# One gathered row per node: a lane's first segment merged with its carried sum between two edge passes

## The chip, the cores and the metric

The kernel runs on one core of a Trainium2 chip. Times are microseconds of the device for one execution of the whole program. Where a median stands, it is over the runs shown; the trace and the profile page come from one further execution. The core's engines are named as in the profile: PE (TensorE), DVE (VectorE), ACT (ScalarE), POOL (GpSimd), SP (SyncE, which here issues DMAs).

## The reference

One block of a graph transformer over 6250 nodes of 256 features and 106250 edges (50000 pairs in both directions and a self loop per node), which are sorted by their destination. All is float32.

```
xn = layernorm(x)
x = x + gat(gat) + linear_attention(xn)          # L0_gnn + L0_mix
x = x + mixture_of_experts(layernorm(x))         # L0_ffn: 8 experts, 3 layers each

def gat_conv(x, W, attn_l, attn_r, src, dst, n_nodes):   # first 8 heads x 64, then 1 head x 256
    feat = (x @ W).reshape(n_nodes, H, D)
    e = leaky_relu(el[src] + er[dst], 0.2)
    m = segment_max(e, dst)
    ex = exp(e - m[dst])
    denom = segment_sum(ex, dst)
    out = segment_sum(ex / denom[dst] * feat[src], dst)
x = gat_conv(xn, W1, ...); x = elu(x); out = gat_conv(x, W2, ...)
```

Both graph layers are softmax-weighted sums over the edges that end in a node, so over a stretch ("segment") of neighbouring edges.

## The kernel before, in words

The program is a chain of stages that each engine passes in the same order, with a barrier between them: `node_pass` (layer norm, features of the first layer, to 165 us), `index_pass` (the edge lists and where each segment lies, to 310), `edge_pass` for the first layer with the linear attention (`Mixing`) beside it (to 1678), `hidden_pass` (elu and the features of the second layer, 1681 to 1925), `edge_pass` for the second layer with the experts (`Experts`) beside it (to the end).

**An edge pass.** The edges lie in Q = 13 blocks; a block has 128 lanes (partitions) of J = 64 edges that follow each other. A block is worked in PB = 4 parts n of G = 16 steps j (n runs over NB = 52, j over 16, step j takes one edge of each lane). Per step GpSimd gathers the 128 source rows by an indirect DMA into `e_rows` (L1349); it may do so as soon as VectorE is done with the step that had the place before (two parts of 16 steps are buffered in the first layer, three in the second). ScalarE weighs the rows with the edge's exponential (L1481), in the first layer VectorE does half of it for a whole part (L1427). `head` prepares the exponents of the next part, at step 12 (first layer) or 6 (second) of the part before. VectorE runs a segmented sum along the lane: `e_ring[j] = e_ring[j-1] * same + e_rows[j]` (L1458), a ring of two halves of eight steps. After each half SP stores it (`scratch_sums`, L1322), so that the last row of each segment is a finished sum with its denominator and its maximum ("row": sums of 512 or 256, then 8 or 1 denominators, then 8 or 1 maxima).

**Tails.** A segment can reach over several lanes and over blocks. At the end of a block, class `Tails` takes each lane's last row (`fin`), and with a scan over lanes on VectorE, an exponential on ScalarE and a product on TensorE works out what is carried into each lane (`tl`) and into the next block (`cr`, `cb`). It does so during the first part of the next block (`vector` at steps 3, 6, 8, 12 of L1217). SP stores `tl` as a table of its own, with one row more for the next block (`sync_out`, L1246, in SP's order ahead of the second half's store of that part).

A node's value is therefore in two rows: the sum where its segment ends (`scratch_sums`), and what was carried into the lane where that is (`scratch_tails_a`, `scratch_tails_b`). Three columns of an index tile tell, per node, where its starts are scattered, and the two rows.

**hidden_pass.** 52 groups of 121 nodes. GpSimd gathers both rows of a group (L1550), up to 12 groups ahead, and scatters the second layer's `er` (L1542). For four groups at a time `shares` joins two maxima, asks ScalarE for two exponentials and works out two factors; per group VectorE multiplies both rows and adds them:

```
for j in range(2):
    v = at[:, j, 0:512].rearrange("p (h e) -> p h e", h=8)
    last = nc.vector.tensor_tensor(v, v, broad(q[:, g % 2, i, j, :], L.dim), ALU.mult)
...
nc.vector.tensor_tensor(agg[:, b, :], at[:, 0, 0:512], at[:, 1, 0:512], ALU.add).then_inc(agg_ready, 1)
```

Then ScalarE and VectorE do the elu, TensorE turns the result (L1683), ScalarE copies it, TensorE multiplies it with the weights (L1675), ScalarE copies and stores it.

**Experts.** While the second layer's edges run, GpSimd gathers for each finished block g the rows of its nodes (`e_grow`, 4 groups of 121, two rows each, L1822), from part n = 4g + 8 on, one after each of the first eight row gathers. VectorE joins them in the third part of a block (`below` at step 3, `shares` at 7, four `join`), which waits for them; the experts' three layers follow on TensorE, with ScalarE taking the results of the first two (`keep`, L2025) and VectorE adding the third (L1878). Each step's place in a part is written out by hand in `vector`, `scalar`, `pool`, `tensor` and `sync`. TensorE's order is a fixed list of its own.

## Time and profile before

| what | us |
|---|---|
| median of 3 runs | 3573.76 (3570.53 to 3576.53) |
| the profiled execution | 3580.84 |
| its span in the trace | 3579.0 |

| engine | busy us | share |
|---|---|---|
| TensorE | 2172.3 | 61% |
| VectorE | 2343.1 | 65% |
| ScalarE | 1908.1 | 53% |
| GpSimd | 2166.8 | 61% |

The shares are means over stages with different limits; what a stage costs is read from its own stretch. GpSimd's busy time is that of its DMA instructions; the time between two of them isn't counted. "Remote" as releaser is an event that the profile can't name.

### The profile page before, as it was taken

To read this page: it belongs to the slowest core of one execution; us is meant where nothing else is said; L and a number is where in the kernel's file an instruction comes from. 1 tells how busy PE (TensorE), PEld (TensorE's weight loads), DVE (VectorE), ACT (ScalarE), POOL (GpSimd) and SP (SyncE) were. 2 spreads that over 40 slices of the span, in tenths; PEclk is the share of its full clock that TensorE was granted. 3 is DMA by queue.
4 is the path that set the end of the run, shared out by engine and by line. 5 is a ranking of instruction groups with operands and counts; after the bars stand their busy time and mean duration, and the time that the engine had idled before them with its cause. 6 is when DMAs were issued, how large, how long until landed. Compare 5 with 4: busy or idle time off the path is not lost. (4 is left out here: it accounts for less than half of the span.)

```text
span 3579.0 us, 33860 instructions
## 1 busy us (share of the span) xinstructions
PE 2172.3 (61%) x7289; PEld 1360.5 (38%) x7289; DVE 2343.1 (65%) x5584; ACT 1908.1 (53%) x6229; POOL 2166.8 (61%) x2067
## 2 busy tenths in 40 slices
PE   6700555554554444543663004878888888988999
PEld 5600333333333332322452002445454444544665
DVE  6872788987788888886784244555565555655732
ACT  3301878887777676775452233444554454544632
POOL 2337667766677676773775676666666666666300
PEclk9855666666656555655897557999898999989999
DMA  6414899998999999996554475555555555555410
GB/s 225 122 21 124 326 344 355 358 333 331 339 355 370 344 356 348 361 384 248 155 150 102 141 243 159 168 178 170 171 182 156 183 170 174 190 157 177 153 36 12
DMA packets 249058, 793.62 MB, mean 222 GB/s; under 512 B 72064, under 2 KB 120035, under 8 KB 222197
## 3 DMA queue, kind: packets, MB, share of 16 engines
q0 software_dynamic: 132448, 379.32, 34.2%
q1 hardware_dynamic: 86327, 391.15, 28.6%
q10 hardware_dynamic: 30078, 20.99, 2.4%
q8 instruction: 59, 0.97, 0.1%
q14 instruction: 146, 1.20, 0.1%
HBM read 414.03 MB, written 378.16 MB: 221 GB/s over the span
## 5 line engine op out<-in xcount | busy, mean ns | idle before, releaser
L1349 POOL DMA_INDIRECT e_rows<-scratch_table,k_src x1664 | 1736.6, 1044 | 841.5 <-issue 391.9
L1458 DVE SCALAR_TENSOR_TENSOR e_ring<-e_ring,k_same,e_rows 128x520 f32<-128x520 f32 (+1 forms) x1560 | 966.8, 620 | 487.3 <-ACT e_rows L1481 242.8
L1481 ACT ACTIVATE e_rows<-e_rows 128x64 f32<-128x64 f32 (+1 forms) x4160 | 1197.2, 371 | 49.4 <-issue 34.2
L2116 PE MATMUL e_p_y<-e_wfo,e_h 128*121 128x256 f32 x1664 | 409.1, 400 | 102.5 <-DVE e_y L1878 73.2
L2090 PE MATMUL e_p_a<-e_xt,e_wf 128*128 128x484 f32 x832 | 396.1, 622 | 63.8 <-ACT e_xt L2040 49.7
L2025 ACT ACTIVATE e_h<-e_p_a,e_shift,e_scale 128x484 f32<-128x484 f32 x208 | 153.5, 751 | 468.4 <-remote 256.2
L2116 PEld LDWEIGHTS e_p_y<-e_wfo,e_h 128*121 128x121 f32 x1664 | 318.9, 194 | 207.7 <-issue 89.5
L2102 PE MATMUL e_p_b<-e_h,e_wf 128*128 128x484 f32 x832 | 362.6, 579 | 3.6 <-issue 3.6
L1878 DVE SCALAR_TENSOR_TENSOR e_y<-e_p_y,e_w,e_y 121x256 f32<-121x256 f32 x416 | 180.9, 476 | 270.2 <-remote 144.5
L2090 PEld LDWEIGHTS e_p_a<-e_xt,e_wf 128*128 128x128 f32 x832 | 171.1, 209 | 237.6 <-issue 157.7
L971 PE MATMUL e_p_kv<-e_wkv,nd_feat 128*121 128x512 f32 x208 | 188.4, 1057 | 97.5 <-DVE nd_feat L876 66.6
L1427 DVE TENSOR_TENSOR e_rows<-e_rows,e_shared 128x4096 f32<-128x4096 f32 x52 | 229.7, 4417 | 26.4 <-issue 10.2
L2102 PEld LDWEIGHTS e_p_b<-e_h,e_wf 128*128 128x128 f32 x832 | 155.0, 192 | 173.5 <-issue 168.7
L1007 PE MATMUL e_p_q<-k_ident,e_low 121*128 121x121 f32 x104 | 32.7, 415 | 294.3 <-DVE e_low L902 278.0
L2025 ACT ACTIVATE e_h<-e_p_b,e_shift,e_scale 128x484 f32<-128x484 f32 x208 | 150.5, 748 | 109.2 <-PE e_p_b L2102 64.2
L985 PE MATMUL e_p_c<-e_vext,e_kphi 121*128 121x129 f32 x208 | 64.5, 405 | 176.2 <-ACT e_low L938 121.0
L1007 PEld LDWEIGHTS e_p_q<-k_ident,e_low 121*128 121x128 f32 x104 | 15.5, 205 | 299.5 <-DVE e_low L902 282.2
L1675 PE MATMUL hi_p_f<-hi_w,hi_ht 128*121 128x272 f32 x416 | 123.8, 449 | 0.3 <-issue 0.2
L1123 PE MATMUL e_p_x<-k_ident,e_fin 128*8 128x128 f32 (+1 forms) x26 | 8.3, 320 | 190.0 <-issue 163.5
L971 PEld LDWEIGHTS e_p_kv<-e_wkv,nd_feat 128*121 128x121 f32 x208 | 58.2, 310 | 165.8 <-issue 89.6
L985 PEld LDWEIGHTS e_p_c<-e_vext,e_kphi 121*128 121x128 f32 x208 | 46.3, 275 | 184.9 <-ACT e_low L938 128.2
L218 POOL DMA_INDIRECT na_found<-in_dst,na_piece x52 | 54.8, 1054 | 96.5 <-DVE na_piece L270 96.5
(405 smaller groups left out, 3556.6 us busy)
## 6 DMA issues: line engine op xcount, KB each, us to landing
scratch_sums<-e_ring SPq DMA_DIRECT2D x104, 2112.0 KB
scratch_sums<-e_ring SPq DMA_DIRECT2D x104, 1032.0 KB
e_rows<-scratch_table,k_src POOLq DMA_INDIRECT x1664
scratch_table<-na_frow ACTq DMA_DIRECT2D x52, 245.8 KB
scratch_table<-hi_frow ACTq DMA_DIRECT2D x52, 124.8 KB
na_x<-in_x SPq DMA_DIRECT2D x13, 484.0 KB
e_wkv<-in_x SPq DMA_DIRECT2D x52, 121.0 KB
scratch_res<-e_wkv SPq DMA_DIRECT2D x52, 121.0 KB
```

The costliest lines, as they stand in the source:

```text
L971: nc.tensor.matmul(self.p_kv[0:BK, :], self.k.feat[:, t, kt, :], self.wkv[:, kt, :], start=kt == 0, stop=kt == 1)
L985: last = nc.tensor.matmul(self.p_c[:, m * (P + 1):(m + 1) * (P + 1)], part[0:BK, m * P:(m + 1) * P], self.vext[:, m, :], start=False, stop ...
L1349: nc.gpsimd.indirect_dma_start(out=rows[:, n % B, g, :], out_offset=None, in_=table, in_offset=bass.IndirectOffsetOnAxis(ap=k.src[:, n * G ...
L1427: c(nc.vector.tensor_tensor(v, v, broad(share(b)[:, AH:H, 1:G1].rearrange("p h j -> p j h"), dim), ALU.mult))
L1458: nc.vector.scalar_tensor_tensor(ring[:, i, j - c0, 0:W + H], prev, k.same[:, n * G + j:n * G + j + 1], rows[:, rb, j, 0:W + H], ALU.mult, ...
L1481: last = nc.scalar.activation(rows[:, rb, j, at], rows[:, rb, j, at], ACT.Copy, scale=rows[:, rb, j, W + h:W + h + 1])
L1675: last = nc.tensor.matmul(p_f[b][0:BK, 0:D + 16], ht[:, b, kt, :], w2[:, kt, :], start=kt == 0, stop=kt == 3)
L1878: last = nc.vector.scalar_tensor_tensor(y, self.p_y[bank][0:BK, i % 2 * D:(i % 2 + 1) * D], self.w[:, i, e:e + 1], y, ALU.mult, ALU.add)
L2025: self.nc.scalar.activation(h[:, e % 2, mt, :], p[mt][:, 0:GN], ACT.Relu, bias=self.shift[:, layer, 2 * e + mt:2 * e + mt + 1], scale=self ...
L2090: last = nc.tensor.matmul(self.p_a[mt][:, 0:GN], self.wf1[:, e, kt, mt * P:(mt + 1) * P], self.xt[:, kt, :], start=kt == 0, stop=kt == 1)
L2102: last = nc.tensor.matmul(self.p_b[mt][:, 0:GN], self.wf2[:, e, kt, mt * P:(mt + 1) * P], self.h1[:, e % 2, kt, :], start=kt == 0, stop=kt ...
L2116: last = nc.tensor.matmul(self.p_y[bank][0:BK, i * D:(i + 1) * D], self.h2[:, e % 2, kt, v:v + BK], self.wfo[:, e, kt, :], start=kt == 0, ...
```

## The change

A lane's first segment that ends in a block is the only one that something can be carried into. After the change GpSimd gathers, per block and lane, the row in which that segment ends into a buffer of its own (`head`), VectorE merges it with the carried sum `tl` (a common maximum, an exponential on ScalarE, two multiplies and an add), and SP stores the 128 merged rows behind the block's own rows (RP = CAP + P rows per block). A node's index then points at one row: a merged one, or one of the block's. The place of the first segment's end (`k.slot`) is worked out in `index_pass`.

```diff
+    def gather(self, pool, q):
+        pool.wait_ge(self.stored[0], 16 * PB * (q + 1))
+        pool.wait_ge(self.stored[1], 16 * PB * (q + 1))
+        wait(pool, self.merged, q)
+        self.nc.gpsimd.indirect_dma_start(out=self.head[:, :], out_offset=None, in_=self.sums[0:q * RP + CAP, :],
+                                          in_offset=bass.IndirectOffsetOnAxis(ap=self.k.slot[:, q:q + 1], axis=0)
+                                          ).then_inc(self.slot_in, 16)
+
+    def pool(self, pool, n, j):
+        if n % PB == 2 and n >= PB and j == 4:
+            self.gather(pool, n // PB - 1)
+
+    def vector_top(self, dve, q):
+        dve.wait_ge(self.slot_in, 16 * (q + 1))
+        dve.wait_ge(self.fixed, 16 * (q + 1))
+        nc.vector.tensor_tensor(self.gm[:, :], self.tl[:, L.max:L.row], self.head[:, L.max:L.row], ALU.max).then_inc(self.top_step, 1)
+        dve.wait_ge(self.top_step, q + 1)
+        nc.vector.tensor_tensor(self.dd[:, 0, :], self.tl[:, L.max:L.row], self.gm[:, :], ALU.subtract)
+        nc.vector.tensor_tensor(self.dd[:, 1, :], self.head[:, L.max:L.row], self.gm[:, :], ALU.subtract).then_inc(self.merge_asked, 1)
...
+    def vector_merge(self, dve, q, part):
+        if part < 2:
+            row = (self.tl, self.head)[part]
+            dve.wait_ge(self.merge_exp, q + 1)
+            v = row[:, 0:W].rearrange("p (h e) -> p h e", h=H)
+            c(nc.vector.tensor_tensor(v, v, broad(self.ss[:, part, :], L.dim), ALU.mult))
+            c(nc.vector.tensor_tensor(row[:, W:W + H], row[:, W:W + H], self.ss[:, part, :], ALU.mult))
+        else:
+            c.done()
+            nc.vector.tensor_copy(self.tl[:, L.max:L.row], self.gm[:, :])
+            nc.vector.tensor_tensor(self.tl[:, 0:W + H], self.tl[:, 0:W + H], self.head[:, 0:W + H], ALU.add).then_inc(self.merged, 1)
...
+        if at == G + 9:
+            self.vector_top(dve, q)
+        if at in (G + 12, G + 13, G + 14):
+            self.vector_merge(dve, q, at - G - 12)
...
+    def sync_fix(self, sp, q):
+        sp.wait_ge(self.ready, q + 1)
+        sp.dma_start(self.tl[P - 1:P, :], self.cb[P - 1:P, :]).then_inc(self.fixed, 16)
     def sync_out(self, sp, q):
-        sp.wait_ge(self.ready, q + 1)
-        sp.wait_ge(self.out, 16 * (2 * q + 2))
-        sp.dma_start(self.tails[1 + q * TR:1 + q * TR + P, :], self.tl[:, :]).then_inc(self.out, 16)
-        if q < Q - 1:
-            sp.dma_start(self.tails[(q + 2) * TR:(q + 2) * TR + 1, :], self.cr[P - 1:P, :]).then_inc(self.out, 16)
+        sp.wait_ge(self.merged, q + 1)
+        sp.dma_start(self.sums[q * RP + CAP:(q + 1) * RP, :], self.tl[:, :]).then_inc(self.out, 16)
...
                     if i == 1 and n % PB == 0 and n:
+                        tails.sync_fix(sp, n // PB - 1)
+                    if i == 1 and n % PB == 1 and n >= PB:
                         tails.sync_out(sp, n // PB - 1)
...
-                nc.vector.tensor_tensor(agg[:, b, :], at[:, 0, 0:512], at[:, 1, 0:512], ALU.add).then_inc(agg_ready, 1)
+                nc.vector.tensor_tensor(agg[:, b, :].rearrange(by_head, h=8), rows[:, n % HB, 0:512].rearrange(by_head, h=8),
+                                        broad(rec[:, g % 2, i, :], L.dim), ALU.mult).then_inc(agg_ready, 1)
...
-        if i == 0 and j == 0:
-            pool.wait_ge(self.stored[0], 16 * PB * (g + 1))
-            pool.wait_ge(self.stored[1], 16 * PB * (g + 1))
-            pool.wait_ge(self.tails.out, self.tails.outs(g))
+        if i == 0:
+            pool.wait_ge(self.tails.out, 16 * (g + 1))
...
-        nc.vector.tensor_tensor(y, self.rows[:, i, 1, 0:D], y, ALU.add).then_inc(self.joined, 1)
+        nc.vector.scalar_tensor_tensor(y, self.rows[:, i, 0:D], self.rec[:, i:i + 1], y, ALU.mult, ALU.add).then_inc(self.joined, 1)
```

At the end of the first edge pass the last block's gather, `vector_top`, the exponential and the three merges follow directly on the tail chain; in the second pass they stand in the parts behind the loop.

In the hidden pass, GpSimd's order before (`hi_rows` are the nodes' rows, `nd_er` what is scattered):

```order
L1550 DMA hi_rows<-scratch_sums,k_index 121x528
L1550 DMA hi_rows<-scratch_tails_a,k_index 121x528
L1542 DMA scratch_starts_b<-nd_er,k_index 106496x1
L1550 DMA hi_rows<-scratch_sums,k_index 121x528
L1550 DMA hi_rows<-scratch_tails_a,k_index 121x528
```

and with the change:

```order
L1617 DMA scratch_starts_b<-nd_er,k_index 106496x1
L1624 DMA hi_rows<-scratch_rows_a,k_index 121x528
L1617 DMA scratch_starts_b<-nd_er,k_index 106496x1
L1624 DMA hi_rows<-scratch_rows_a,k_index 121x528
L1617 DMA scratch_starts_b<-nd_er,k_index 106496x1
```

A group has two indirect DMAs instead of three.

In the first edge pass, VectorE's order in the second part of a block, from the end of `head` to the next part's L1427 (`e_d` is what `head` gives), before:

```order
L1418 TENSOR_TENSOR e_d<-e_eext,e_mext 128x8x16
L1458 SCALAR_TENSOR_TENSOR e_ring<-e_ring,k_same,e_rows 128x520
L876 SCALAR_TENSOR_TENSOR nd_feat<-e_p_q,e_low 128x242
L1458 SCALAR_TENSOR_TENSOR e_ring<-e_ring,k_same,e_rows 128x520 x3
L1427 TENSOR_TENSOR e_rows<-e_rows,e_shared 128x16x256
```

and with the change (`e_head` is the gathered row):

```order
L1497 TENSOR_TENSOR e_d<-e_eext,e_mext 128x8x16
L1322 TENSOR_TENSOR e_tl<-e_tl,e_ss 128x512
L1323 TENSOR_TENSOR e_tl<-e_tl,e_ss 128x8
L1537 SCALAR_TENSOR_TENSOR e_ring<-e_ring,k_same,e_rows 128x520
L1322 TENSOR_TENSOR e_head<-e_head,e_ss 128x512
L1323 TENSOR_TENSOR e_head<-e_head,e_ss 128x8
L908 SCALAR_TENSOR_TENSOR nd_feat<-e_p_q,e_low 128x242
L1537 SCALAR_TENSOR_TENSOR e_ring<-e_ring,k_same,e_rows 128x520
L1326 COPY e_tl<-e_gm 128x8
L1327 TENSOR_TENSOR e_tl<-e_tl,e_head 128x520
L1537 SCALAR_TENSOR_TENSOR e_ring<-e_ring,k_same,e_rows 128x520 x2
L1506 TENSOR_TENSOR e_rows<-e_rows,e_shared 128x16x256
```

Six operations stand between the ring steps, all behind `head`; the maximum and the two differences stand ahead of it, at step 9.

In the second edge pass, GpSimd's order before, from one block's result gathers (`e_grow`) to the next ones:

```order
L1822 DMA e_grow<-scratch_tails_b,e_index 121x258
L1349 DMA e_rows<-scratch_table,k_src 128x264
L1822 DMA e_grow<-scratch_sums,e_index 121x258
L1349 DMA e_rows<-scratch_table,k_src 128x264
L1822 DMA e_grow<-scratch_tails_b,e_index 121x258
L1349 DMA e_rows<-scratch_table,k_src 128x264 x16
L1334 DMA e_er<-scratch_er,k_dst 128x8
L1349 DMA e_rows<-scratch_table,k_src 128x264 x41
L1822 DMA e_grow<-scratch_sums,e_index 121x258
```

and with the change:

```order
L1864 DMA e_grow<-scratch_rows_b,e_index 121x258
L1427 DMA e_rows<-scratch_table,k_src 128x264
L1864 DMA e_grow<-scratch_rows_b,e_index 121x258
L1427 DMA e_rows<-scratch_table,k_src 128x264 x20
L1412 DMA e_er<-scratch_er,k_dst 128x8
L1427 DMA e_rows<-scratch_table,k_src 128x264 x13
L1292 DMA e_head<-scratch_rows_b,k_slot 128x258
L1427 DMA e_rows<-scratch_table,k_src 128x264 x28
L1864 DMA e_grow<-scratch_rows_b,e_index 121x258
```

Four result gathers for eight, each followed by one row gather, and the new gather 28 row gathers ahead of the next four.

## Rows read from the trace of the kernel before

**Rows 1.** The page: span, and busy time of each engine with its share.

```profile
span 3579.0 us, 33860 instructions
...
PE 2172.3 (61%) x7289; PEld 1360.5 (38%) x7289; DVE 2343.1 (65%) x5584; ACT 1908.1 (53%) x6229; POOL 2166.8 (61%) x2067
```

**Rows 2.** Stretches (us, busy us of each engine, PEclk, DMA share, GB/s).

```profile
310.00:1678.00 1368.00, 682.98 (x2106) 439.25 (x2106) 1121.67 (x1987) 1007.09 (x4055) 932.90 (x844) 0.61 0.92 342
1681.00:1925.00 244.00, 150.93 (x624) 108.69 (x624) 176.85 (x357) 110.19 (x273) 177.51 (x156) 0.84 0.53 141
...
2108.00:3336.00 1228.00, 969.47 (x3004) 562.07 (x3005) 684.38 (x2087) 590.25 (x1339) 791.50 (x803) 0.88 0.56 174
3336.00:3420.00 84.00, 84.00 (x290) 51.01 (x289) 55.96 (x162) 49.64 (x108) 12.48 (x13) 1.00 0.35 123
```

**Rows 3.** Hidden pass by line (busy us, mean ns | idle before); then L1614 alone.

```profile
L1675 PE MATMUL hi_p_f<-hi_w,hi_ht 128*121 128x272 f32 x416 | 123.8, 449 | 0.3 <-issue 0.2
...
L1542 POOL DMA_INDIRECT scratch_starts_b<-nd_er,k_index x52 | 60.0, 1154 | 29.9 <-issue 15.1 <-ACT nd_er L1639 14.7
L1550 POOL DMA_INDIRECT hi_rows<-scratch_sums,k_index x52 | 59.2, 1139 | 67.9 <-issue 67.9
...
L1683 PE MATMUL hi_p_t<-k_ident,hi_hid 121*128 121x121 f32 x208 | 37.5, 310 | 91.4 <-DVE hi_hid L1601 58.1 <-issue 33.2
...
L1614 DVE TENSOR_TENSOR hi_agg<-hi_rows x52: 691/692/717, 1700.1 to 1910.3; 121x512 f32<-121x512 f32 x52
```

**Rows 4.** SP's tail stores, L1249: first and last start, in us.

```profile
L1249 SPq DMA_DIRECT2D scratch_tails_a<-e_tl x13: 319/342/343, 475.6 to 1677.5; - x13
L1249 SPq DMA_DIRECT2D scratch_tails_b<-e_tl x13: 319/320/320, 2108.4 to 3419.6; - x13
```

**Rows 5.** Waits of the second edge pass: us in total, times, longest.

```profile
ACT e_h L2025 <- remote: 291.3, 36, 17.8
```

**Rows 6.** Timeline in one round's second part: start, us, idle before; ScalarE, then GpSimd.

```profile
2475.51 0.75 ACT L2025 ACTIVATE e_h<-e_p_a,e_shift,e_scale 128x484 f32<-128x484 f32 x1 [17.70 <-remote]
...
2470.37 1.03 POOL L1822 DMA_INDIRECT e_grow<-scratch_tails_b,e_index  x1 [0.30 <-issue]
2471.71 0.95 POOL L1349 DMA_INDIRECT e_rows<-scratch_table,k_src  x1 [0.30 <-issue]
```

**Rows 7.** First edge pass, VectorE's groups, 400 to 1610 (48 parts).

```profile
L1458 DVE SCALAR_TENSOR_TENSOR e_ring<-e_ring,k_same,e_rows 128x520 f32<-128x520 f32 x709 | 536.1, 756 | 128.7 <-ACT e_rows L1481 59.3 <-DMA na_x<-in_x 17.5 <-issue 6.5
...
L1192 DVE TENSOR_TENSOR e_cr<-e_tl,e_ts 128x520 f32<-128x520 f32 x12 | 8.4, 700 | 0.4
L1164 DVE TENSOR_TENSOR e_ts<-e_fin,e_ss 128x512 f32<-128x512 f32 x12 | 8.4, 697 | 0.0
...
L1166 DVE TENSOR_TENSOR e_ts<-e_fin,e_ss 128x8 f32<-128x8 f32 x12 | 1.9, 158 | 0.0
```

**Rows 8.** First edge pass, two parts of a block, columns as in rows 2.

```profile
676.00:698.00 22.00, 15.71 (x47) 9.79 (x46) 20.21 (x31) 19.78 (x81) 16.51 (x15) 0.67 0.99 370
698.00:723.00 25.00, 14.60 (x47) 9.20 (x46) 20.31 (x39) 20.17 (x82) 19.52 (x19) 0.69 1.01 390
```

**Rows 9.** First pass's end: SP; DMA rate in 0.75 us slices from 1655.

```profile
1669.42 0.34 SPq L1322 DMA_DIRECT2D scratch_sums<-e_ring  x1
...
1681.17 0.38 SPq L1533 DMA_DIRECT2D hi_w<-in_w  x1
...
GB/s 0 0 0 0 0 0 0 382 481 383 360 360 541 518 23 0 61 104 0 0 360 360 563 518 360 360 360 0 0 0 0 344 17 0 0 11 72 322 358 211
```

**Rows 10.** Second edge pass, VectorE's groups by line.

```profile
L1878 DVE SCALAR_TENSOR_TENSOR e_y<-e_p_y,e_w,e_y 121x256 f32<-121x256 f32 x320 | 139.0, 476 | 163.1 <-remote 139.6 <-issue 16.7 <-PE e_p_y L2116 6.5
L1922 DVE TENSOR_TENSOR e_grow<-e_grow,e_gq 121x512 f32<-121x512 f32 x44 | 30.3, 688 | 4.3 <-DVE e_gq L1915 3.0 <-issue 1.2
...
L1926 DVE TENSOR_TENSOR e_y<-e_grow,e_y 121x256 f32<-121x256 f32 x44 | 18.8, 427 | 5.7 <-issue 1.9 <-DVE e_grow L1922 1.8
```

**Rows 11.** Index pass, 222 to 310: GpSimd's scatters.

```profile
L412 POOL DMA_INDIRECT scratch_starts<-nd_er,k_index x52 | 57.7, 1109 | 74.1 <-DVE at_ones L712 58.5 <-issue 15.6
```

More of the change, by code:

```diff
@@ L627, in _ @@
             c(V.tensor_copy(vals[:, 3, :], own_len[:, :]))
+            c(V.tensor_tensor(vals[:, 4, :], own_len[:, :], small, ALU.mult))
             c.done()
-            for i in range(4):
+            for i in range(5):
                 c(V.tensor_tensor(mk[:, i % 2, :, :], turn[:, :, :], across(vals[:, i, :]), ALU.mult))
@@ L711, in _ @@
+            c(V.tensor_copy(k.has[:, :], p_r[0:BK, 2 * NB:3 * NB]))
             c.done()
@@ L784, in _ @@
             pe.wait_ge(turn_asked, 1)
-            for i in range(4):
+            for i in range(3):
                 last = nc.tensor.transpose(p_r[0:BK, i * NB:(i + 1) * NB], place[:, i, :], k.ident[0:NB, 0:NB])
@@ L1064, in pool_last @@
     def pool_last(self, pool):
-        pass
+        self.tails.gather(pool, Q - 1)
     def vector_last(self, dve):
@@ L1071, in vector_last @@
         self.tails.vector_join(dve, Q - 1)
+        self.tails.vector_top(dve, Q - 1)
+        for part in range(3):
+            self.tails.vector_merge(dve, Q - 1, part)
     def scalar_first(self, act):
@@ L1156, in scalar_exp @@
         act.wait_ge(self.exp_asked, q + 1)
-        wait(act, self.ready, q)
+        wait(act, self.merged, q)
         self.nc.scalar.activation(self.ss[:, :, :], self.dd[:, :, :], ACT.Exp).then_inc(self.exp_done, 1)
@@ L1180, in vector_join @@
         c.base, c.n = q * 6, 1
-        dve.wait_ge(self.out, 16 * (2 * q + 2))
+        wait(dve, self.out, 16 * q)
         c(nc.vector.tensor_tensor(self.tl[:, 0:W].rearrange("p (h e) -> p h e", h=H),
@@ L1308, in _ @@
             sp.dma_start(er[:, 1, :, :].rearrange("p j h -> p (j h)"), starts_by_lane[:, 1, :]).then_inc(er_in[1], 16)
-            out = sums.rearrange("(q p j) r -> q p j r", p=P, q=Q)
+            out = [sums[q * RP:q * RP + CAP, :].rearrange("(p j) r -> p j r", p=P) for q in range(Q)]
             work.sync_first(sp)
-            tails.sync_none(sp)
             for n in range(NB):
@@ L1548, in _ @@
                 wait(pool, agg_ready, n - HB + 1)
-                for i, (at, src) in enumerate([(1, a["sums1"]), (2, k.tails1)]):
-                    nc.gpsimd.indirect_dma_start(out=rows[:, b, i, :], out_offset=None, in_=src,
-                                                 in_offset=bass.IndirectOffsetOnAxis(ap=k.index[:, at, n:n + 1], axis=0)
-                                                 ).then_inc(rows_in[b], 16)
+                nc.gpsimd.indirect_dma_start(out=rows[:, b, :], out_offset=None, in_=k.sums1,
+                                             in_offset=bass.IndirectOffsetOnAxis(ap=k.index[:, 1, n:n + 1], axis=0)
+                                             ).then_inc(rows_in[b], 16)
                 if n >= HB:
@@ L1650, in _ @@
                 nc.scalar.activation(ex[:, b, :], neg[:, b, :], ACT.Exp).then_inc(ex_ready, 1)
-                if i == 2 and g < Q - 1:
-                    exponents(g + 1)
                 if n >= 1:
@@ L1820, in gather @@
                 pool.wait_ge(self.ordered, 1)
-        src = self.k.tails2[0:1 + (g + 1) * TR, :] if j else self.a["sums2"][0:(g + 1) * CAP, :]
-        nc.gpsimd.indirect_dma_start(out=self.rows[:, i, j, :], out_offset=None, in_=src,
+        nc.gpsimd.indirect_dma_start(out=self.rows[:, i, :], out_offset=None, in_=self.k.sums2[0:(g + 1) * RP, :],
                                      in_offset=bass.IndirectOffsetOnAxis(
-                                         ap=self.index[:, 1 + j, g * KB + i:g * KB + i + 1], axis=0)
+                                         ap=self.index[:, 1, g * KB + i:g * KB + i + 1], axis=0)
                                      ).then_inc(self.rows_in[i], 16)
     def pool(self, pool, n, j):
-        if n % PB == 0 and n >= 2 * PB and j < 2 * KB:
-            self.gather(pool, n // PB - 2, j // 2, j % 2)
+        if n % PB == 0 and n >= 2 * PB and j < KB:
+            self.gather(pool, n // PB - 2, j)
     def pool_last(self, pool):
-        for g in (Q - 2, Q - 1):
-            for i in range(KB):
-                for j in range(2):
-                    self.gather(pool, g, i, j)
+        for i in range(KB):
+            self.gather(pool, Q - 2, i)
+        self.tails.gather(pool, Q - 1)
+        for i in range(KB):
+            self.gather(pool, Q - 1, i)
     def vector_first(self, dve):
@@ L1994, in vector @@
         if kq == 2:
-            if j == 3:
-                self.below(dve, g)
             if j == 7:
```

222 lines of the change are left out of this document (102 added, 120 removed).

## Prediction, made before the changed kernel ran

> **What bounds the kernel now.** I read the page first [rows 1]: no engine is busy for more than 65% of the span, so there is no single bound and each stage is read by itself. The table of stretches [rows 2] shows four that the change touches. In the first edge pass (310 to 1678) VectorE is busy for 1122 of 1368 us and the DMA engines for 0.92 of the time; TensorE is half idle. In the hidden pass (1681 to 1925) GpSimd is full: its 156 indirect DMAs take 177.5 / 156 = 1.14 us each, and 0.30 us of issue goes ahead of each, as in the run of [rows 6], so 156 x (1.138 + 0.30) = 224 of 244 us. TensorE, next, has 123.8 + 37.5 = 161 us there [rows 3]. In the second edge pass (2108 to 3336) eleven rounds of four blocks take 1228 us, 111.6 each; the twelfth, for which all rows are already in, takes 84 us with TensorE busy without a break [rows 2, 4]. So 28 us of each round are not TensorE's work. The waits of that pass [rows 5] say where ScalarE sits: 291 us for something that the profile can't name, ahead of TensorE's first- and second-layer results. One such place [rows 6]: ScalarE stands for 17.7 us and takes `e_p_a` at 2475.51, just after GpSimd's unbroken run of gathers ended at 2472.66. From 3420 on TensorE alone sets the pace.
>
> **The hidden pass.** Each of 52 nodes loses one of its two gathers: 1.14 + 0.30 = 1.44 us of GpSimd, 75 us in all, which leaves 2.88 us per node. VectorE loses a multiply, the add and most of `shares`, ScalarE the exponents; both were below GpSimd. The next bound is TensorE with 161 / 52 = 3.10 us per node at the mixed clock (0.84 in the mean) that it had. Nodes now begin from 1700.1 to 1910.3 [rows 3], 51 steps of 4.12 us. I take 3.25, a little over TensorE's own work, since between its two steps it waits on ScalarE's copy: 210 - 51 x 3.25 = 44 us, and 3 us because the first `shares` needs four gathers instead of eight and no round trip to ScalarE. Together -47. Bounds: GpSimd's 2.88 us gives -66; a TensorE that stays at 1.2 GHz for more of the time (3.6 us a node) gives -27.
>
> **The merge in the first edge pass.** For each of 13 blocks VectorE gets a maximum, two differences, two small multiplies and a copy (all of eight columns, 0.16 us), two multiplies of 128 x 512 (0.70) and an add of 128 x 520 (0.70), by the same operations in [rows 7]: 6 x 0.16 + 3 x 0.70 = 3.1 us, of which 2.6 come after `head` of the next block. Twelve fall into the loop: 37 us if nothing hides them. In the block where they are put (the second of four, 676 to 698) VectorE is busy for 20.2 of 22 us [rows 8], so they lie on its path. In the block behind it it is busy for 20.3 of 25 us while the DMA engines are at 1.01, and over 48 blocks it stands 129 us ahead of ring steps, 59 of them for ScalarE [rows 7]; some of a delay is given back there. I take three quarters: +28. Bounds: all of it, +37, and +5 if the waits of the next blocks swallow it. ScalarE's added exponential of 16 columns lies beside VectorE's ring steps.
>
> **What waits for the new gather there.** GpSimd's gather of block q stands four row gathers into the block of rows numbered 4q+6 and waits for the stores of block q. With two row buffers GpSimd comes there when VectorE is four of sixteen steps behind block q, 6 us of a block of 25, when the last 2.1 MB store is just out. The same store at the pass's end had the DMA engines to itself and took 6 us [rows 9]; under full load I take twice that, so GpSimd stands for 6 us, to 12 us into the block. Its other twelve row gathers (1.3 us each) are out 16 us later, at 28, and `head` wants them at step 12 of the next block, at 44: the wait is hidden by 16 us less the landing, and I put it at 0. With that cover gone it is 6 us a round. SP holds the merged rows' store until step 14, and behind it the load of an input tile that isn't due for a block: 0.
>
> **The end of the first edge pass** has no cover. The last store goes out at 1669.42 and the DMA engines are idle again from about 1675 [rows 9], so the last gather lands by about 1679, in the shadow of the tail chain that ends at 1677.5. Behind that now come the one-row copy into `tl` (some 2 us, as the small tail store there, out at 1677.5 [rows 4] and moved by 1679.8), the merge (3.1 us and an exponential) and only then the store, where before the store alone stood ahead of the hidden pass's first load at 1681.17: 5 to 7 us more, +6. One rule speaks against the change here. The Trainium skill ("DMA: Bandwidth & Descriptors", section "Anatomy of one DMA — SWDGE (gpsimd) path") gives every such DMA a fixed cost of about 2 us beside its bytes at 436 GB/s. An estimate by that page is 2.6 us for the 270 KB gather, so that a gather on the chain would make the end +9.
>
> **The second edge pass.** Per round GpSimd issues 70 indirect DMAs for 73 (four result gathers for eight, and one new one): 3 x 1.33 [rows 6] = 4.0 us less. VectorE loses 4 x (0.69 + 2 x 0.44 - 0.48) = 4.3 us of joins [rows 10] and five small steps, 0.8, and gets the merge at half width, 6 x 0.16 + 3 x 0.43 = 2.2. So -2.9 us, on an engine busy for 684 of 1228 us. Neither is the bound; what counts is the 28 us of late releases. If these go with GpSimd's issues, 3 of 73 take 1.2 us a round from them, and VectorE adds little: -1.5 x 11 = -16. Two new waits stand against it, both on GpSimd with row gathers queued behind. The one for the stores of block q comes three blocks ahead of VectorE: some 25 us, with rows of two more blocks in store, 0. The one for the merged rows stands ahead of the four result gathers. The merged rows go out at step 14 of the second block; four result gathers with row gathers between are 4 x 1.33 + 3 x 1.25 = 9.1 us [rows 6], and 2 to 3 us of landing on either side make 14 to 15. `shares` asks nine steps later, 9/16 x 28 = 15.8. It just fits: 0, with up to +6 a round at the far end. The gain's far end: the run that ends at 2472.66 loses its eight interleaved result gathers, 8 x 1.33 = 10.6 us a round, -117 in all. Behind 3420 the last join has a round of TensorE's own to hide in: 0, at most +5.
>
> **Ahead of all this** the index pass gets some ten operations of 128 x 832 (about 1 us each) beside GpSimd's 52 scatters of 1.11 + 0.30 us, 73 us [rows 11], which cover them; uncovered they would cost 10. One more masked sum ahead of the scatters has no cover: +1.
>
> **Sum.** -47 + 28 + 6 - 16 + 1 = -28. The profiled execution took 3580.84 us (span 3579.0 [rows 1] and 1.84 around it), 7.1 over the median of 3573.76. So 3552.8 by the profile's measure, and 3546 as a median.
>
> **The rivals.** (1) Clear signals: in the second edge pass GpSimd now stands still at places where releases were late, and the long run is gone. For it: the release three microseconds after a run's end, and the 84 us of a round without row gathers. Against: GpSimd runs without a break through the hidden pass too, where nodes still come at GpSimd's own pace; and a GpSimd that stood has a backlog, so another long run comes later. It gives 3546 - (117 - 16) = 3445.
>
> (2) Slower: GpSimd's wait for the stores in the first edge pass. The place is the row gathers queued behind the new one, the price 6 us a round, 12 x 6 = 72, giving 3618. It decides from the point where the stores and the postponed gathers land more than 16 us late. For it: the DMA engines stand at 0.99 and 1.01 in just the two blocks [rows 8] that have to take the postponed gathers. Against: in those blocks VectorE is still busy for 20 us of 22 and 25.
>
> (3) Late result rows in the second edge pass: `shares` waits 6 us a round, 11 x 6 = 66, giving 3612. For it: a margin of one microsecond. Against: `shares` and the joins get 5 us shorter just there.
>
> (4) The merge is swallowed by waits: +5 for +28, giving 3523. For it: the 59 us for ScalarE. Against: the full block in which it lies.
>
> **How the numbers follow.** Chances: the forecast 0.38, (1) 0.15, (2) 0.2, (3) 0.1, (4) 0.13, none of them 0.04. The likeliest case's own range is 3520 to 3570 (hidden pass 27 to 66, merge 5 to 37). The whole range goes from a part of (1), 3470, to (2), 3620; outside are most of (1) and the rest, 0.18. A measurement of this kernel tells about 0.2%, 7 us, from no change. Faster: 0.33 of the first case, (1) and (4), 0.61. Within 0.2%: the rest of the first case and none of them, 0.09. Slower: (2) and (3), 0.30.
>
> **What would show it.** Hidden pass: some 197 us for 244, and gaps on GpSimd that wait for something. First edge pass: rounds of 102 to 103 us for 100 in the mean [rows 4], idle time ahead of ring steps shrunk; if rows are late, `head` waits for a DMA. Its end: merge operations for 5 to 7 us behind the tail chain. Second edge pass: rounds near 110 us; under (1) the unnamed waits of ScalarE fall from 291 us by a third or more; under (3) a wait for a DMA stands ahead of the reciprocal in `shares`. The prediction is wrong if the second edge pass moves by more than 40 us either way: there I know where the time is lost and not why.

## The result, and the profile after

The changed kernel took 3736.73 us as a median of 9 runs (3722.88 to 3749.16), the kernel before 3574.59 over 10. The ratio is 1.0458 with a 95% interval of 1.0437 to 1.048: slower by 4.6%, where 3546 was forecast. The page, as in [rows 1]:

```profile
span 3734.0 us, 33634 instructions
...
PE 2187.3 (59%) x7292; PEld 1357.9 (36%) x7292; DVE 2253.8 (60%) x5492; ACT 1914.0 (51%) x6229; POOL 2077.4 (56%) x1989
```

VectorE and GpSimd each do 89 us less and the span is 155 us longer, so what they gained is waiting (TensorE's busy time grew by 15 us, ScalarE's by 6). The stretches say where, with the columns of [rows 2]: first edge pass, hidden pass, and eleven rounds and then one of the second edge pass.

```profile
310.00:1694.00 1384.00, 682.28 (x2106) 436.87 (x2106) 1150.98 (x2104) 1014.04 (x4068) 952.03 (x859) 0.61 0.92 341
1694.00:1878.00 184.00, 134.26 (x624) 97.78 (x624) 99.05 (x189) 106.42 (x261) 117.13 (x105) 0.88 0.47 115
...
2038.00:3490.00 1452.00, 1005.09 (x3026) 575.45 (x3026) 645.94 (x2047) 594.88 (x1344) 766.38 (x788) 0.81 0.46 146
3490.00:3574.50 84.50, 79.91 (x265) 47.47 (x265) 51.96 (x158) 50.33 (x109) 9.76 (x10) 0.95 0.33 118
```

By SP's marks in both traces (the tail copies and stores, the first load of the hidden pass, GpSimd's first gather of the second pass) the 155 us add up:

| stretch | before | after | difference | forecast |
|---|---|---|---|---|
| to the first tail in the first edge pass | 475.6 | 478.5 | +3.0 | +1 |
| from there to VectorE's last ring step | 1193.1 | 1197.2 | +4.1 | +28 |
| from there to the hidden pass's first load | 12.5 | 18.8 | +6.3 | +6 |
| hidden pass, to GpSimd's next stage | 250.5 | 183.4 | -67.0 | -47 |
| second edge pass, to its first tail | 176.8 | 160.7 | -16.1 | 0 |
| its twelve rounds | 1311.2 | 1535.9 | +224.7 | -16 |
| behind the last tail | 159.4 | 159.4 | 0 | 0 |

The -16.1 ahead of the second pass's first tail is not the change's doing: run 1 below, which up to there does what the kernel before does, has 160.8 us in that stretch. The 3 us to the first tail of the first pass are no finding either; run 1 has 466.0 there.

**First edge pass.** VectorE's groups from 400 to 1610, as in [rows 7]; the same stretch and the same columns:

```profile
L1537 DVE SCALAR_TENSOR_TENSOR e_ring<-e_ring,k_same,e_rows 128x520 f32<-128x520 f32 x706 | 533.5, 756 | 104.1 <-ACT e_rows L1560 28.1 <-DMA na_x<-in_x 25.7 <-issue 5.2
...
L1327 DVE TENSOR_TENSOR e_tl<-e_tl,e_head 128x520 f32<-128x520 f32 x11 | 7.6, 690 | 0.0
L1322 DVE TENSOR_TENSOR e_tl<-e_tl,e_ss 128x512 f32<-128x512 f32 x11 | 7.5, 685 | 0.0
```

The merge's operations cost what was said (0.69 us), but the idle time ahead of ring steps fell from 128.7 to 104.1 us, and the part for ScalarE from 59 to 28: most of the merge lies in waits. At the pass's end, VectorE, GpSimd and SP (three timelines, start and duration):

```profile
1687.32 0.17 DVE L1304 TENSOR_TENSOR e_gm<-e_tl,e_head 128x8 f32<-128x8 f32 x1 [2.76 <-DMA e_tl<-e_cb]
...
1683.62 0.94 POOL L1292 DMA_INDIRECT e_head<-scratch_rows_a,k_slot  x1 [49.52 <-issue]
...
1684.58 0.51 SPq L1286 DMA_DIRECT2D e_tl<-e_cb  x1
1690.33 0.34 SPq L1331 DMA_DIRECT2D scratch_rows_a<-e_tl  x1
1694.48 0.39 SPq L1608 DMA_DIRECT2D hi_w<-in_w  x1
```

The one-row copy holds VectorE for 2.8 us, the merge follows for 3.0, and then the store: +6.3 as forecast. The Trainium skill ("DMA: Bandwidth & Descriptors", section "Anatomy of one DMA — SWDGE (gpsimd) path") has about 2 us fixed for a DMA on GpSimd's path, and 2.6 us is an estimate by it for this gather. Here VectorE began 3.7 us behind the gather's issue and 2.7 us behind that of the copy, which SP issues. The copy is the wait that ended last, so the gather wasn't on the chain; issued only 1 us ahead of the copy, it missed it by little.

**Hidden pass.** Groups by line, then the nodes' multiply alone, as in [rows 3]:

```profile
L1624 POOL DMA_INDIRECT hi_rows<-scratch_rows_a,k_index x52 | 59.8, 1150 | 26.2 <-issue 13.7 <-POOLq L113 10.7 <-DVE hi_agg L1669 1.8
L1617 POOL DMA_INDIRECT scratch_starts_b<-nd_er,k_index x52 | 57.2, 1101 | 40.2 <-ACT nd_er L1690 25.2 <-issue 15.0
...
L1669 DVE TENSOR_TENSOR hi_agg<-hi_rows,hi_rec x52: 671/686/743, 1708.1 to 1856.3; 121x512 f32<-121x512 f32 x52
```

51 steps in 148.2 us are 2.91 us a node: 1.15 + 1.10 us of GpSimd's two DMAs and twice 0.30 of issue are 2.85. GpSimd is still the bound; TensorE came down with it, to 134 us from 151 in the stretch, at a mean granted clock of 0.88 for 0.84.

**Second edge pass.** Waits from 2100 to 3300, as in [rows 5]:

```profile
ACT e_h L2047 <- remote: 491.7, 41, 34.4
DVE e_y L1921 <- remote: 207.2, 19, 18.3
POOL e_grow L1864 <- issue: 140.2, 36, 19.6
POOL e_head L1292 <- issue: 138.4, 9, 17.1
...
DVE e_grec L1941 <- DMA e_grow<-scratch_rows_b,e_index: 39.0, 8, 5.1
```

GpSimd now stands twice a round for some 15 us: ahead of the new gather, which in the program waits for the stores, and ahead of the result gathers, which wait for the merged rows (the profile names no releaser). Rows are hardly late for that: VectorE waits 39 us for result rows, 4 a round, and for no row gather. What grew are the waits without a name, from 291 to 492 us for ScalarE and from 140 to 207 for VectorE. TensorE's granted clock fell too, from 0.88 to 0.81 in the eleven rounds, but its busy time rose there by 36 us only, of 224 that the rounds grew. One place of a round, GpSimd, then VectorE, ScalarE and TensorE:

```profile
2447.73 0.95 POOL L1427 DMA_INDIRECT e_rows<-scratch_table,k_src  x1 [0.30 <-issue]
2463.51 1.26 POOL L1864 DMA_INDIRECT e_grow<-scratch_rows_b,e_index  x1 [14.83 <-issue]
...
2511.20 0.95 POOL L1427 DMA_INDIRECT e_rows<-scratch_table,k_src  x1 [0.30 <-issue]
2517.28 0.95 POOL L1427 DMA_INDIRECT e_rows<-scratch_table,k_src  x1 [5.13 <-DVE e_ring L1537]
...
2497.54 0.87 DVE L1921 SCALAR_TENSOR_TENSOR e_y<-e_p_y,e_w,e_y 121x256 f32<-121x256 f32 x2 [10.07 <-issue]
...
2515.74 0.88 DVE L1921 SCALAR_TENSOR_TENSOR e_y<-e_p_y,e_w,e_y 121x256 f32<-121x256 f32 x2 [16.94 <-remote]
...
2517.19 1.48 ACT L2047 ACTIVATE e_h<-e_p_a,e_shift,e_scale 128x484 f32<-128x484 f32 x2 [33.20 <-remote]
...
2480.18 3.62 PE L2134 MATMUL e_p_y<-e_wfo,e_h 128*121 128x256 f32 x16
...
2483.63 3.41 PE L2108 MATMUL e_p_a<-e_xt,e_wf 128*128 128x484 f32 x8
```

GpSimd stands for 14.8 us, then issues 38 gathers in 48.6 us without a break. TensorE is done with `e_p_y` at 2483.80 and with `e_p_a` at 2487.04, but only 4 to 5 us behind the run do VectorE (for the second half of `e_p_y`) and ScalarE (for `e_p_a`) begin on them, some 30 us late. It is the picture of [rows 6], with a longer run ahead of it. The end of the run is not what lets every result through: VectorE got the first half of the same `e_p_y` at 2497.54, some 14 us late and in the middle of the run.

### The profile page after: what moved, and what is told of

It is laid out like the page before. It is cut to its first block and busy times, and to the rows that moved or that the text cites. A ratio compares the mean times of both kernels' runs of the same rounds, so it can differ in the third digit from the quotient of the medians.

```text
span 3734.0 us, 33634 instructions
## 1 busy us (share of the span) xinstructions
PE 2187.3 (59%) x7292; PEld 1357.9 (36%) x7292; DVE 2253.8 (60%) x5492; ACT 1914.0 (51%) x6229; POOL 2077.4 (56%) x1989
## 5 line engine op out<-in xcount | busy, mean ns | idle before, releaser
L1427 POOL DMA_INDIRECT e_rows<-scratch_table,k_src x1664 | 1730.5, 1040 | 770.3 <-issue 409.7
L2108 PE MATMUL e_p_a<-e_xt,e_wf 128*128 128x484 f32 x832 | 382.0, 590 | 64.5 <-issue 62.3
L2120 PE MATMUL e_p_b<-e_h,e_wf 128*128 128x484 f32 x832 | 393.5, 619 | 30.2 <-ACT e_h L2047 23.7
L2120 PEld LDWEIGHTS e_p_b<-e_h,e_wf 128*128 128x128 f32 x832 | 166.0, 208 | 225.5 <-issue 216.1
L2108 PEld LDWEIGHTS e_p_a<-e_xt,e_wf 128*128 128x128 f32 x832 | 159.9, 194 | 224.1 <-issue 213.0
L1864 POOL DMA_INDIRECT e_grow<-scratch_rows_b,e_index x52 | 56.0, 1076 | 210.9 <-issue 160.7
L1292 POOL DMA_INDIRECT e_head<-scratch_rows_b,k_slot x13 | 12.5, 962 | 216.9 <-issue 210.6
L1723 PE MATMUL hi_p_f<-hi_w,hi_ht 128*121 128x272 f32 x416 | 111.1, 413 | 0.0
```

The source lines that it names most:

```text
L1427: nc.gpsimd.indirect_dma_start(out=rows[:, n % B, g, :], out_offset=None, in_=table, in_offset=bass.IndirectOffsetOnAxis(ap=k.src[:, n * G ...
L1723: last = nc.tensor.matmul(p_f[b][0:BK, 0:D + 16], ht[:, b, kt, :], w2[:, kt, :], start=kt == 0, stop=kt == 3)
L2108: last = nc.tensor.matmul(self.p_a[mt][:, 0:GN], self.wf1[:, e, kt, mt * P:(mt + 1) * P], self.xt[:, kt, :], start=kt == 0, stop=kt == 1)
L2120: last = nc.tensor.matmul(self.p_b[mt][:, 0:GN], self.wf2[:, e, kt, mt * P:(mt + 1) * P], self.h1[:, e % 2, kt, :], start=kt == 0, stop=kt ...
```

## The experiments

**Theory of the long run:** GpSimd that stands gets a backlog, since VectorE frees buffers meanwhile; it works it off in one unbroken run, and while such a run lasts TensorE's results reach ScalarE and VectorE late. **Rivals:** rows that come late through the waits; or the added steps of the merge. A round means the mean of the twelve rounds between the tails; unnamed waits are ScalarE's for first- and second-layer results, 2100 to 3300. The runs from the fifth on were on three other chips, on which the kernel before took 3619 (5 to 8), 3624 (9 to 11) and 3632 us (12), so only ratios compare; the changed kernel itself was not run there.

| run | ratio to before (95%) | round, us | unnamed waits, us |
|---|---|---|---|
| before | 1 | 109.3 | 291 |
| the change | 1.0458 (1.0437 to 1.048) | 128.0 | 492 |
| 1, before, one wait added | 1.0287 (1.0231 to 1.0344) | 118.1 | 409 |
| 2, both gathers later | 0.972 (0.9665 to 0.9775) | 105.3 | 388 |
| 3, the change with pauses | 0.995 (0.9928 to 0.9973) | 112.1 | 0 |
| 4, before with pauses | 1.0238 (1.0165 to 1.0311) | 118.3 | 26 |
| 5, first rows' gather later | 1.0046 (1.0021 to 1.0072) | 117.7 | 470 |
| 6, result gathers later | 0.9958 (0.9928 to 0.9988) | 116.3 | 485 |
| 7, at most eight under way | 1.0263 (1.0196 to 1.0329) | 125.1 | 479 |
| 8, both later, pause after 16 | 0.9709 (0.9646 to 0.9772) | 108.8 | 371 |
| 9, both later again | 0.9698 (0.9664 to 0.9732) | 106.5 | 385 |
| 10, both later, short pauses | 0.9649 (0.961 to 0.9687) | 105.5 | 387 |
| 11, both later, fills | 0.96 (0.9552 to 0.9647) | 105.7 | 341 |
| 12, as 11, shares later | 0.9575 (0.9538 to 0.9611) | 106.7 | 276 |

**1. The kernel before with one wait.** Nothing else of the change is in it.

```diff
                     wait(pool, summed, (n - B) * G + g + 1)
+                    if L is L2 and n % PB == 2 and n >= PB and g == 5:
+                        pool.wait_ge(stored[0], 16 * (n - 2))
+                        pool.wait_ge(stored[1], 16 * (n - 2))
```

> The kernel before, with one wait added and nothing else: in the second edge pass GpSimd waits, five row gathers into the part numbered 4q+6, until block q's stores have landed, as the changed kernel does there; there is no new gather, no merge, and the nodes keep their two rows. Theory of the long run (GpSimd that has stood works off a backlog in one unbroken run, and while that runs TensorE's results reach ScalarE and VectorE late): a round grows from 109 us by about half of the 19 us that the change cost, so 3574 becomes 3650 to 3700. Theory of late rows (the waits cost because rows then arrive too late for VectorE): there are two more parts in the buffers, so nothing, 3565 to 3590. Theory of the merge (the added steps on VectorE, ScalarE and SP cost it): nothing, 3565 to 3590.

Its waits from 2100 to 3300, of ScalarE and of GpSimd for a DMA:

```profile
ACT e_h L2028 <- remote: 408.6, 54, 28.7
...
POOL e_rows L1352 <- DMA na_x<-in_x: 4.6, 1, 4.6
```

and of VectorE for gathered rows, both of them ahead of 2200:

```profile
DVE e_gm L1901 <- DMA e_grow<-scratch_tails_b,e_index: 25.0, 1, 25.0
DVE e_z L1402 <- DMA e_rows<-scratch_table,k_src: 6.4, 1, 6.4
```

One stand in its timeline:

```profile
2433.60 0.94 POOL L1352 DMA_INDIRECT e_rows<-scratch_table,k_src  x1 [13.45 <-DVE e_ring L1461]
```

Slower by 2.9%, within the range set for the long run, and GpSimd's stand of 13.4 us is followed by runs of 23 and 29 gathers. (The releaser named is the last one that the profile saw; VectorE's step had long been done.) No merge is there, and rows come late twice, by 31 us of the 106 that the twelve rounds grew, and not once from 2200 on: that falls on the long run's side.

**2. Both gathers later.** They stand where what they wait for has landed; the work is the change's.

```diff
-        if n % PB == 2 and n >= PB and j == 4:
+        late = self.L is L2
+        if n % PB == (3 if late else 2) and n >= PB and j == (12 if late else 4):
             self.gather(pool, n // PB - 1)
...
-        if n % PB == 0 and n >= 2 * PB and j < KB:
-            self.gather(pool, n // PB - 2, j)
+        if n % PB == 1 and n >= 2 * PB and 2 <= j < 2 + KB:
+            self.gather(pool, n // PB - 2, j - 2)
...
-            if j == 7:
+            if j == 9:
                 self.shares(dve, g)
-            if j in (7, 10, 11, 13):
-                self.join(dve, g, (7, 10, 11, 13).index(j))
+            if j in (9, 11, 12, 13):
+                self.join(dve, g, (9, 11, 12, 13).index(j))
```

> The changed kernel with two gathers of the second edge pass put later in GpSimd's order, so that what they wait for has landed: the gather of the lanes' first rows one part and eight steps later, the four result gathers one part and two steps later, with shares two steps later and the joins at steps 9, 11, 12, 13. The work is the same. Long run: no standing, no long run, a round of 105 to 112 us instead of 128, 3490 to 3550 in all. Late rows: shares now waits for the result rows a few us a round, the rest comes back, 3520 to 3600. Merge: the steps are all still there, 3700 to 3750.

```profile
ACT e_h L2048 <- remote: 387.8, 48, 20.4
DVE e_grec L1942 <- DMA e_grow<-scratch_rows_b,e_index: 61.4, 9, 11.5
...
POOL e_head L1292 <- issue: 3.4, 11, 0.3
```

Of its waits in the same stretch: the new gather has only its 0.3 us of issue ahead, the longest unnamed wait fell from 34 to 20 us, and the kernel is 2.8% faster than before (3476 us, a little under the 3490 set as the least; the round is in its range). The merge's steps are all there, so they don't cost the time. Result rows do come late now, 61 us in all, the price of the later place.

**3 and 4. Pauses.** After each eighth row gather of the second pass GpSimd waits for that gather's landing; in the change, and in the kernel before.

```diff
                                                  ).then_inc(rows_in[n % B], 16)
+                    if L is L2 and g % 8 == 7:
+                        pool.wait_ge(rows_in[n % B], 16 * (n // B * G + g + 1))
```

> The changed kernel; in the second edge pass GpSimd waits after every eighth row gather until that gather's rows have landed, some 2 us, eight times a round. No run is then longer than some 12 gathers. Long run, if the break is what lets TensorE's results through: a round falls from 128 us to 110 to 118, 3560 to 3640. Long run, if the whole backlog has to be worked off first: 16 us of GpSimd's time more a round, 3740 to 3850. Late rows: later by the pauses, 3740 to 3850. Merge: 3720 to 3760.

> The kernel before with the same pauses of GpSimd after every eighth row gather of the second edge pass. Long run, if the break lets the results through: the 25 us that a round has over TensorE's 84 shrink, by up to 10 us a round, 3450 to 3550. Long run, if the backlog counts: between no change and 60 us slower, 3570 to 3640. Late rows and merge: GpSimd has some 18 us a round to spare, so no change, 3560 to 3590.

The change with pauses, waits from 2100 to 3300:

```profile
ACT e_h L2049 <- PE e_p_a L2110: 302.3, 110, 20.3
POOL e_rows L1427 <- DMA e_rows<-scratch_table,k_src: 206.5, 70, 6.8
DVE e_z L1480 <- DMA e_rows<-scratch_table,k_src: 329.2, 43, 17.2
DVE e_grec L1943 <- DMA e_grow<-scratch_rows_b,e_index: 123.0, 11, 11.3
```

and the kernel before with them:

```profile
POOL e_rows L1349 <- DMA e_rows<-scratch_table,k_src: 206.5, 57, 7.4
DVE e_gm L1900 <- DMA e_grow<-scratch_tails_b,e_index: 373.8, 10, 43.3
...
ACT e_h L2027 <- remote: 26.2, 7, 5.5
```

The unnamed waits are gone, all 492 us in the one and all but 26 of 291 in the other; ScalarE now waits for a TensorE that has just finished. That is the sharpest evidence for the theory. But each pause costs 3.0 us and more, 207 us in 1200, and GpSimd is the bound: 70 gathers of 1.27 us and eight pauses are 113 us, the round that the one shows. Rows do come late now: in the change VectorE waits 329 us for row gathers, in the kernel before 374 us for result rows, 37 a round. So the change gains 4.9% by the pauses and the kernel before, with 73 gathers, loses 2.4%. Its 3673 us lie outside all three ranges that I had set, since I had put a pause at 2 us and GpSimd's spare time at 18.

**5 and 6. One gather each.** The first rows' gather alone (first part of the diff of 2), and the result gathers alone (the rest).

> The changed kernel with only the gather of the lanes' first rows put one part and eight steps later in the second edge pass; the four result gathers stay where they wait for the merged rows. Long run: one of the two stands of some 15 us a round goes, and with it one of the two long runs (24 gathers), but the longer one (37 gathers) stays: a round of 115 to 122 us instead of 128, 3580 to 3670. Merge: no change, 3720 to 3760.

> The changed kernel with only the four result gathers put one part and two steps later (with shares and the joins behind them); the gather of the first rows stays where it waits for the stores. Long run: the stand ahead of the 37 gathers goes, the one ahead of the 24 stays, as in the kernel before with one wait added: a round of 112 to 120 us, 3550 to 3650. Merge: no change, 3720 to 3760.

GpSimd's waits, first of 5, then of 6:

```profile
POOL e_grow L1865 <- issue: 173.6, 37, 20.7
...
POOL e_head L1292 <- issue: 3.1, 10, 0.3
```

```profile
POOL e_head L1292 <- issue: 141.2, 10, 17.6
...
POOL e_grow L1864 <- issue: 13.4, 44, 0.3
```

Each stand that is left is as long as before, and the runs behind it too (35 and 38 gathers in 5, 22 in 6). Against the change's 1.0458, removing one gives 4.1%, the other 5.0%, both 7.4%. Against run 2, with neither, the stand ahead of the result gathers alone (run 5) costs 3.3% and the one ahead of the first rows' gather alone (run 6) 2.4%: the two together do more harm than their sum.

**7. At most eight under way.** The row gathers count on four semaphores a part; after each fourth GpSimd waits for the four ahead of these.

```diff
-        rows_in = s.sems("rows_in", B)
+        QN = 4 if L is L2 else 1
+        rows_in = s.sems("rows_in", B * QN)
...
-                                                 ).then_inc(rows_in[n % B], 16)
+                                                 ).then_inc(rows_in[n % B * QN + g * QN // G], 16)
+                    if QN > 1 and g % 4 == 3 and n * G + g > 4:
+                        m, f = (n, g // 4 - 1) if g > 4 else (n - 1, 3)
+                        pool.wait_ge(rows_in[m % B * QN + f], (m // B + 1) * 64)
...
```

> The changed kernel; the row gathers of the second edge pass count on four semaphores for each part, and after each fourth GpSimd waits until the four gathers ahead of these have landed. So no more than eight row gathers are under way, and GpSimd stands only when they pile up. If what holds TensorE's results back is the pile of gathers under way, the unnamed waits of ScalarE (584 us) fall by more than half and a round from 128 us to 105 to 115, 3480 to 3600. If it is GpSimd's issuing without a break, whatever has landed, the wait is always met already and nothing changes: 3700 to 3770.

```profile
ACT e_h L2052 <- remote: 478.6, 33, 34.9
```

The unnamed waits stay, with the longest at 34.9 us, and the runs are 38 long as before. GpSimd never waits for the four, so no more than eight were under way anyhow, and a bigger pile isn't what it takes; these land in time, run or no run. Smaller piles were not tried by this. That the ratio is 1.9% better than the change's isn't explained; the expectation of no change (3700 and more) missed by that.

**8, 10, 11. How long and what kind of break.** All on the kernel of run 2, beside which run 9 is that kernel again, on the chip of runs 10 and 11. The diffs show what is added to it, and of 10 and 11 not the new semaphores and the buffer.

Run 8, a full pause after every sixteenth gather:

```diff
+                    if L is L2 and g == G - 1:
+                        pool.wait_ge(rows_in[n % B], 16 * (n // B * G + g + 1))
```

Run 10, after every eighth a wait for the sixth of these eight:

```diff
+                    if QN > 1 and g % 8 == 7:
+                        pool.wait_ge(rows_in[n % B * QN + g // 8 * 2], (n // B + 1) * 16 * 6)
```

Run 11, after every eighth a fill of a buffer that nobody reads:

```diff
+                    if L is L2 and g % 8 == 7:
+                        wait(pool, idled, n * 2 + g // 8)
+                        nc.gpsimd.memset(idle[:, :], 0.0).then_inc(idled, 1)
```

> The kernel of the run in which both gathers were put later, with one pause of GpSimd for each part of the second edge pass: after the sixteenth row gather it waits until that one has landed, some 3 us, four times a round. If a break every sixteen gathers is enough to let TensorE's results through: the unnamed waits of ScalarE fall from 388 us to below 150, and a round from 106 us to 98 to 103, 3410 to 3450. If GpSimd's time counts more: 12 us more a round at the worst, 3480 to 3600.

> The kernel with both gathers put later once more, unchanged, as the measure for the two others on the same chip: 0.966 to 0.978 of the kernel before.

> Both gathers later, and after every eighth row gather of the second edge pass GpSimd waits until the sixth of these eight has landed, which ought to be a stand of about 0.5 to 1.5 us instead of 3. If so short a break lets TensorE's results through: ScalarE's unnamed waits fall from 388 us below 100 and a round from 106 us to 95 to 102, 0.94 to 0.962 of the kernel before. If it takes a longer break: the waits stay above 250 us and the round at 104 to 110, 0.968 to 0.985.

> Both gathers later, and after every eighth row gather of the second edge pass GpSimd fills a tile of 128 x 1664 that nobody reads, 1.5 us by the one such fill of the kernel before; it doesn't stand, but for that time it issues no gather. If it is enough that no gather is issued: ScalarE's unnamed waits fall from 388 us below 100, the round is GpSimd's 90 + 12 us, 100 to 104, 0.955 to 0.97 of the kernel before. If GpSimd has to stand: the waits stay above 250 us and the round grows to 106 to 115, 0.972 to 0.995.

ScalarE's unnamed waits in 8, 10 and 11:

```profile
ACT e_h L2050 <- remote: 371.3, 67, 17.2
```

```profile
ACT e_h L2052 <- remote: 387.3, 66, 20.0
```

```profile
ACT e_h L2053 <- remote: 341.1, 79, 17.9
```

A full pause after sixteen gathers leaves them, with a round of 108.8 us and not the 98 to 103 hoped for, where one after eight, in the change and in the kernel before, took them away; a pause shorter than a landing leaves them too, and its ratio of 0.9649 is a little under the range set for that. The fill of 1.5 us leaves most, yet the kernel is 1% faster than run 9 (0.9600 against 0.9698, intervals apart), with GpSimd's own waits for buffers down to 72.5 us from 253.7 (1880 to 3450). Neither of the two outcomes I had set for it fits: the waits stayed above 250 us and the time still fell. Nor is it shown that the fills did it: of the 41 us between the two profiled executions 9 lie in the twelve rounds and 28 ahead of the first tail, a stretch that takes 152 us in run 8, without fills, and 179 in run 9.

**12. shares two steps later**, on run 11.

```diff
-            if j == 9:
+            if j == 11:
                 self.shares(dve, g)
-            if j in (9, 11, 12, 13):
-                self.join(dve, g, (9, 11, 12, 13).index(j))
-            if j == 14:
+            if j in (11, 12, 13, 14):
+                self.join(dve, g, (11, 12, 13, 14).index(j))
+            if j == 15:
                 self.spread(dve, g)
```

> The kernel with both gathers later and the fills on GpSimd, and shares put two steps later (step 11), the joins at steps 11 to 14 and the means at step 15. In the run before, VectorE waited ahead of the reciprocal in shares for the result rows, 96 us in 1200 us of the second edge pass. If that wait is on the path: it falls below 40 us, a round shortens by 2 to 5 us, and the kernel takes 0.945 to 0.957 of the kernel before, where it was 0.960. If VectorE only waits there for what else it would wait for: 0.957 to 0.968.

```profile
ACT e_h L2053 <- remote: 275.7, 66, 14.4
...
DVE e_grec L1947 <- DMA e_grow<-scratch_rows_b,e_index: 102.3, 10, 24.8
```

The wait for result rows didn't shrink (96 to 102 us), and the ratio of 0.9575 can't be told from 0.9600: inconclusive. Runs 11 and 12 are the fastest versions, some 4% faster than the kernel before and 8% faster than the change.

**What the waits are worth.** The unnamed waits stand in the table for the same 1200 us, in which there are 9 rounds of one kernel and 11 of another. Per round they are 52 us in the change, 50 in run 7, 46 and 47 in runs 5 and 6 and 34 in runs 2, 8, 9 and 10, and the round falls with them from 128 us to 105 to 109; in run 12 they are 25, and the round is no shorter (106.7). The kernel before has 27 and run 1 has 40, for 9 us more of round. So the waits and the round go together, but not at one price. The longest of them goes roughly with the length of the runs of gathers: 32 to 35 us with runs of 38 (the change, 5, 7), 29 with runs of 23 and 29 (1), 20 with runs of mostly 15 to 22 (2), 5.5 with runs of up to 15 (4), none with runs of up to 12 (3).

The length alone is not the cause, though. In the hidden pass of the kernel before GpSimd issues runs of 58 and of 80 indirect DMAs some 1.4 us apart, and TensorE's results reach ScalarE at most 5 us late (1700 to 1900):

```profile
ACT hi_frow L1638 <- remote: 30.0, 10, 5.1
```

What the second edge pass has beside it was not tried.

## Why the prediction was wrong

The step that failed is the second edge pass, "two new waits stand against it ... 0". I priced a wait on GpSimd by the rows that come late through it, found rows for two more blocks in store, and put it at nothing. The rows were indeed in store (runs 1 and 2), and still one such wait alone cost 2.9%. The price lies in what follows a stand, the unbroken run, during which TensorE's results came late (runs 1 to 4). For the result gathers the sum of 14 to 15 us "just fits" asked only whether the rows reach `shares` in time; GpSimd's own stand of as much had no place in it. It stood in the prediction only as an argument against rival (1): "a GpSimd that stood has a backlog, so another long run comes later". I had even read 28 us of late releases a round in the trace and tied them to GpSimd's runs; the conclusion that a change which makes the runs longer makes them worse had a place neither in the sum nor among the rivals. -16 forecast for the rounds, +225 measured. That the scale is given by GpSimd's number of gathers (3 of 73) was the wrong measure: in this pass it went with how long they follow each other without a break. Why TensorE's results are held back there stays open.

Of the rivals, (1) had the sign wrong. (2) and (3) had the sign right through other mechanisms: in the first edge pass the postponed gathers cost next to nothing, and result rows came late for 39 us in 1200, 4 a round, of which run 2 shows that it can be borne.

The other steps: the merge was mis-sized, +28 for +4; rival (4) was right there, since VectorE's waits for ScalarE fell by 31 us, and eleven merges of 3.1 us take 34. The hidden pass was mis-sized by 20 us: TensorE's 3.10 us a node were no floor. The 161 us behind them add two lines whose matmuls overlap; [rows 2] has TensorE busy for 150.9 us in the whole stage, 2.90 a node, at the clock that it had then. GpSimd's 2.85 set the pace, which stood as the bound of -66. The end of the first pass held (+6 for +6.3), though by little, as the gather nearly came onto the chain; the index pass (+1 for +3) can't be told from nothing.

## What to carry to other kernels

A wait put into the queue of an engine that runs ahead is not free because its consumers have stock: ask what the engine does when it comes out of the wait, and whom the burst disturbs. Put a dependent gather where its condition has long been met, even if it is then later in the order; here that, with `shares` and the joins moved behind it, turned +4.6% into -2.8%. And where a profile ties an "unnamed" wait to some activity, a change that lengthens that activity has to be charged for it, even if the price of one such wait isn't fixed: here 18 us more of them a round went with 23 us of round (the change against run 2), and 14 with 9 (run 1 against the kernel before).

## What the runs showed of the hardware

- In the second edge pass results of TensorE reached ScalarE and VectorE up to 35 us late while GpSimd issued indirect gathers at a spacing of 1.25 us without a break. A stand of 3 us after every eight gathers removed these waits in the change (492 us to none) and nearly so in the kernel before (291 to 26); one after every sixteen, tried on the kernel of run 2, did not (371). A limit of eight gathers under way, which was always met, left them (479 us). In the hidden pass, with gathers of longer rows and scatters some 1.4 us apart, TensorE's results came at most 5 us late. What holds the results back is not settled: neither the gathers' size nor their number of rows was varied within one pass.
- A wait for a gather just issued, GpSimd's own, cost 3.0 us (207 us over 70 of them), more than the 2 us that I had taken.
- A fill of 128 x 1664 on GpSimd after every eight gathers, 1.5 us each time, left most of the unnamed waits (341 us of 385), and the kernel with it was 1% faster all the same (0.9600 against 0.9698); why is not known.
